# A decoder layer with a mixture of experts: later loads for the first unit, earlier choice of experts, thirteen units ahead of the tiles, and accumulating loads at the end

**Profiler page.** How to read it: one execution, slowest core, us unless ns; L and a number is a source line. 1 busy time by engine, 2 the same in 40 slices (tenths; PEclk the granted TensorE clock), 3 DMA queues, 4 the chain that set the end, 5 groups by cost and what they waited for, 6 DMA issues and landing times. The chain is left out here.

```text
span 1196.0 us, 32794 instructions
## 1 busy us (share of the span) xinstructions
PE 1084.8 (91%) x13012; PEld 1018.3 (85%) x13012; DVE 801.0 (67%) x1367; ACT 625.8 (52%) x1268; POOL 586.1 (49%) x627
## 2 busy tenths in 40 slices
PE   3889999999999999989758993699999999999994
PEld 3678888999998889978758993699999999999994
DVE  1668877877777787757536641377677677776656
ACT  1245455555555556545445331366666666666536
POOL 4243433434443433243210577267676776667745
PEclk9899999999999999989978997799999999999997
DMA  7585455454455444431013422277777887778453
GB/s 204 97 189 110 78 111 121 90 118 112 89 114 125 100 101 99 140 37 46 20 62 117 168 101 100 80 223 219 216 216 225 237 231 222 218 228 242 99 159 141
DMA packets 283927, 167.64 MB, mean 140 GB/s; under 512 B 210064, under 2 KB 255376, under 8 KB 282768
## 3 DMA queue, kind: packets, MB, share of 16 engines
q1 hardware_dynamic: 267888, 144.38, 43.9%
q0 software_dynamic: 14304, 18.69, 7.9%
q10 hardware_dynamic: 1584, 2.49, 0.6%
HBM read 121.66 MB, written 54.15 MB: 147 GB/s over the span
## 5 line engine op out<-in xcount | busy, mean ns | idle before, releaser
L1571 POOL DMA_INDIRECT total_scratch<-kept_late,slot_place x78 | 145.2, 1861 | 85.1 <-DMA total_scratch<-kept_late,slot_place 66.7
L1433 DVE TENSOR_TENSOR prod<-kept_weights,up 128x512 f32<-128x512 f32 x110 | 75.1, 683 | 139.2 <-ACT kept_weights L1274 139.1
L1560 POOL TENSOR_TENSOR act_lo<-prod,act_hi 128x512 fp32r<-128x512 f32 x78 | 121.2, 1582 | 41.5 <-ACT act_hi L1281 41.5
L1258 ACT ACTIVATE we_hi<-w_raw 128x1024 fp32r<-128x1024 f32 x117 | 117.8, 1048 | 23.0 <-DMA w_raw<-in_w_down 22.9
L1274 ACT ACTIVATE kept_weights<-gate 128x512 f32<-128x512 f32 x110 | 64.9, 590 | 110.9 <-PE up L1205 110.8
L677 ACT ACTIVATE p3t<-psum 128x512 f32<-128x512 f32 x128 | 68.7, 596 | 95.7 <-PE psum L526 95.7
L1281 ACT ACTIVATE act_hi<-prod 128x512 fp32r<-128x512 f32 x110 | 69.5, 632 | 90.1 <-DVE prod L1433 88.8
L928 POOL TENSOR_TENSOR ctx_lo<-ctx_t,ctx_hi 128x512 fp32r<-128x512 f32 x16 | 20.6, 1288 | 144.0 <-ACT ctx_hi L587 144.0
L1417 DVE TENSOR_TENSOR we_lo<-w_raw,we_hi 128x1024 fp32r<-128x1024 f32 x60 | 78.2, 1330 | 11.9 <-ACT we_hi L1258 10.4
L848 DVE TENSOR_REDUCE max<-psum 128x16 f32<-128x2048 f32 x32 | 73.3, 2292 | 18.2 <-PE psum L512 18.2
L367 PE MATMUL psum<-kept_room,x_hi 128*128 128x512 f32 (+1 forms) x256 | 63.0, 370 | 18.6 <-POOL x_lo L924 18.6
(11 more groups left out here) (274 smaller groups left out, 3378.3 us busy)
## 6 DMA issues: line engine op xcount, KB each, us to landing
w_raw<-in_w_gate SPq DMA_DIRECT2D x39, 512.0 KB, 3.7
w_raw<-in_w_up SPq DMA_DIRECT2D x39, 512.0 KB, 4.6
w_raw<-in_w_down SPq DMA_DIRECT2D x39, 512.0 KB, 6.4
slots_scratch<-in_empty SPq DMA_DIRECT2D x39, 258.0 KB, 3.5
kept_weights<-slots_scratch SPq DMA_DIRECT2D x39, 258.0 KB, 4.9
x_t<-in_x_t SPq DMA_DIRECT2D x16, 256.0 KB, 3.4
q_scratch<-qk SPq DMA_DIRECT2D x16, 256.0 KB, 2.2
k_scratch<-qk SPq DMA_DIRECT2D x16, 256.0 KB, 2.8
```

The lines of the kernel that those rows point to most:

```text
L1258: act.activation(w_hi[:, kind, :], raw_of(use)[:, kind, :], ACT.Copy).then_inc(w_hi_done, 1)
L1433: dve.tensor_tensor(prod[:, h, :], silu[:, h, :], up[h][:, :], ALU.mult).then_inc(prod_done, 1)
L1560: pool.tensor_tensor(act_lo[:, n % 2, h * FH:(h + 1) * FH, :], prod[:, h, :].rearrange("p (f n) -> p f n", f=FH), act_hi[:, n % 2, h * FH: ...
L1571: pool.indirect_dma_start(out=scratch["total"], out_offset=bass.IndirectOffsetOnAxis(ap=slot_place[:, i % METAS, j:j + 1], axis=0), in_=y_ ...
```

**Starting point.**

| what | value |
| --- | --- |
| time, median of 3 runs | 1196.56 us (1195.3 to 1200.2) |
| profiled execution: its own time, its span | 1197.8 us, 1196.0 us |
| mean granted TensorE clock | 0.962 |
| TensorE busy | 1084.8 us (91%) |
| VectorE, ScalarE, GpSimd busy | 801.0, 625.8, 586.1 us (67%, 52%, 49%) |
| loads of total_scratch at the end, plain: size, time from issue to landing | 1280 KB 5.6 us; two of 1024 KB 10.2 us; 768 KB 12.6 us |
| adds of a tile's rows to total_scratch, indirect, 78 | 6.6 us to landing |

**Task.**

```python
x = _layernorm(x + attn(x))                 # 16 heads
x = _layernorm(x + xattn(ctx, ctx, x))      # one head
x = _layernorm(x + ffn(x))

def ffn(X):                                 # a pre-norm layer of its own
    X = X + attention(rmsnorm(X, norm1_w)) @ wo
    h2 = rmsnorm(X, norm2_w).reshape(B * S, d)
    probs = softmax(h2 @ router_w)          # 8 experts
    topw, topi = top_k(probs, 2)
    combine = sum(one_hot(topi) * softmax(topw)[..., None], axis=1)
    shared = (silu(h2 @ sh_gate) * (h2 @ sh_up)) @ sh_down
    eout = (silu(h2 @ e_gate) * (h2 @ e_up)) @ e_down     # for each expert
    spec = einsum('etd,te->td', eout, combine)
    return X + shared + spec
```

**Change tried.** load_kept is issued two iterations of the drain later. The largest logit, its exponentials and the first choice move ahead of the first unit, and every later step of the routing moves up by a unit or part of one; so does the matrix product that ranks tokens, and the scatters' pacing by gate_up_ready changes. BEFORE goes from 11 to 13, which leaves three units behind the tiles. At the end the pairs in front are no longer loaded into a buffer of their own and added by GpSimd: GpSimd issues DMAs that add total_scratch to acc as they land (accum_op), in four groups, the first of two pairs. FINISHED and NORMALIZED, which say how many pairs are finished between the last units, follow.

```diff
--- before.py
+++ after.py
@@ -39,7 +39,7 @@
 UT = TOK
 FH = FT // 2
 SHARED = B * S // UT
-BEFORE = 11
+BEFORE = 13
 TILES = 2 * B * S // UT + E - 1
 UNITS = SHARED + TILES
 ROWS = TILES * UT
@@ -48,8 +48,8 @@
 ROW = D + 2
 METAS = 4
 KINDS = ("w_gate", "w_up", "w_down")
-FINISHED = (0, 0, 3, 7, 12)
-NORMALIZED = (0, 0, 0, 2, 6)
+FINISHED = (0, 0, 2)
+NORMALIZED = (0, 0, 0)
 
 
 
@@ -344,7 +344,7 @@
                     sp.dma_start(kept["rows"][:, :, 0:D], scratch["h2"][:, 0:GB, :]).then_inc(kept["loaded"], 16)
 
                 for it in range(PAIRS + MAX_LAG):
-                    if it == PAIRS + 1:
+                    if it == PAIRS + 3:
                         load_kept()
                     for job, lag in SCHEDULE["sp"]:
                         if 0 <= it - lag < PAIRS:
@@ -1007,8 +1007,6 @@
         act_hi = sb("act_hi", [P, 2, FT, UT], F32R)
         act_lo = sb("act_lo", [P, 2, FT, UT], F32R)
         y_rows = kept["late"][:, :].rearrange("p (i j d) -> p i j d", i=3, j=2)
-
-        front = w_raw[:, :, :, :].rearrange("p i k n -> p (i k n)")[:, 0:2 * BEFORE * D].rearrange("p (b d) -> p b d", d=D)
         place = sb("place", [P, B])
         slot_weight = sb("slot_weight", [P, METAS, 2])
         slot_place = sb("slot_place", [P, METAS, 2], I32)
@@ -1071,11 +1069,12 @@
 
         scattered = [sem(f"scattered{i}") for i in range(3)]
 
-        TOTALS = [range(BEFORE, PAIRS), *(range(i, min(i + 4, BEFORE)) for i in range(0, BEFORE, 4))]
+        TOTALS = [range(0, 2), range(BEFORE, PAIRS), range(2, 5), range(5, 9), range(9, BEFORE)]
+        total_of = {pair: g for g, pairs in enumerate(TOTALS) for pair in pairs}
         total_loaded = [sem(f"total_loaded{g}") for g in range(len(TOTALS))]
         meta_done = sem("meta_done")
-        combined, var_done, eps_b_done, rstd_b_done, norm_done, out_stored = (
-            sem(n) for n in ("combined", "var_done", "eps_b_done", "rstd_b_done", "norm_done", "out_stored"))
+        var_done, eps_b_done, rstd_b_done, norm_done, out_stored = (
+            sem(n) for n in ("var_done", "eps_b_done", "rstd_b_done", "norm_done", "out_stored"))
 
         KEPT = 16 * (len(KINDS) + 1)
 
@@ -1159,9 +1158,9 @@
 
                 sp.wait_ge(y_added, 16 * 2 * TILES)
                 sp.wait_ge(w_lo_done, split_count(AFTER_TILES - 1, 2))
-                for g, pairs in enumerate(TOTALS):
-                    rows = slice(2 * pairs[0], 2 * pairs[-1] + 2)
-                    sp.dma_start((front if g else acc)[:, rows, :], totals[:, rows, :]).then_inc(total_loaded[g], 16)
+
+                b = slice(2 * BEFORE, B)
+                sp.dma_start(acc[:, b, :], totals[:, b, :]).then_inc(total_loaded[total_of[BEFORE]], 16)
                 for pair in range(PAIRS):
                     sp.wait_ge(norm_done, pair + 1)
                     sp.dma_start(out[:, 2 * pair:2 * pair + 2, :], acc[:, 2 * pair:2 * pair + 2, :]).then_inc(out_stored, 16)
@@ -1234,7 +1233,7 @@
                         pe.wait_ge(rank_read, 1)
                     if n >= 1 and n != AFTER_TILES:
                         down_unit(n - 1)
-                    if n == 1:
+                    if n == 0:
                         pe.wait_ge(loaded, 16 * 3)
                         pe.wait_ge(ones_b_set, 1)
                         pe.wait_ge(chosen_done, 1)
@@ -1291,14 +1290,15 @@
 
                 def route(n):
 
-                    if n == 0:
+                    if n is None:
                         act.wait_ge(route_max, 1)
                         act.activation(pr[:, :, :], logit[:, :, :], ACT.Exp).then_inc(route_exp, 1)
-                    elif n == 1:
+                    elif n == 0:
                         act.wait_ge(ratio_ready, 1)
                         act.activation(rows["ratio"][:, :], rows["ratio"][:, :], ACT.Exp).then_inc(ratio_exp, 1)
 
                 token_hi(0)
+                route(None)
                 for kind in range(3):
                     split(0, kind)
                 for n in range(UNITS):
@@ -1446,7 +1446,7 @@
                         if n < FIRST_TILE:
                             dve.tensor_copy(pair, src).then_inc(down_read, 1)
                         else:
-                            dve.wait_ge(total_loaded[0], 16)
+                            dve.wait_ge(total_loaded[total_of[pair_of(n)]], 16)
                             dve.tensor_tensor(pair, src, pair, ALU.add).then_inc(down_read, 1)
                     else:
                         if i >= 3:
@@ -1458,7 +1458,7 @@
 
                 def moments(pair):
                     if pair < FIRST_TILE:
-                        dve.wait_ge(combined, pair + 1)
+                        dve.wait_ge(total_loaded[total_of[pair]], 16)
                     else:
                         dve.wait_ge(down_read, pair + TILES + 1)
                     for n in range(2 * pair, 2 * pair + 2):
@@ -1472,11 +1472,12 @@
                     for pair in pairs:
                         moments(pair)
 
-                ROUTING = {(0, 0): (largest,), (0, 1): (choose_first,), (1, 0): (choose_second,), (1, 1): (weigh,),
-                           (2, 0): (count_tiles,), (2, 1): (find_slots, place)}
+                ROUTING = {(0, 0): (choose_second,), (0, 1): (weigh,), (1, 0): (count_tiles, find_slots), (1, 1): (place,)}
+                largest()
                 token_lo(0)
                 for kind in range(3):
                     split_lo(0, kind)
+                choose_first()
                 for n in range(UNITS):
                     i = tile_of(n)
                     if n == AFTER_TILES:
@@ -1540,7 +1541,7 @@
 
                 SENDS = [(0, 0), *((g + 1 - which, which) for g in range(GROUPS) for which in range(2) if g + 1 - which < GROUPS)]
                 for k, (g, which) in enumerate(SENDS):
-                    pool.wait_ge(gate_up_ready, 6 + 7 * k // 8)
+                    pool.wait_ge(gate_up_ready, 4 + k)
                     if which == 0:
                         pool.wait_ge(h_loaded[g], 16 if g else KEPT)
                     weights_of_choice(g, which, k)
@@ -1584,6 +1585,13 @@
                 add_tile(TILES - 2)
                 add_tile(TILES - 1)
 
+                pool.wait_ge(y_added, 16 * 2 * TILES)
+                for g, pairs in enumerate(TOTALS):
+                    if pairs[0] < FIRST_TILE:
+                        b = slice(2 * pairs[0], 2 * pairs[-1] + 2)
+                        pool.wait_ge(down_read, pairs[-1] + 1)
+                        pool.dma_start(acc[:, b, :], totals[:, b, :], accum_op=ALU.add).then_inc(total_loaded[g], 16)
+
                 def root(pair):
 
                     n, k = slice(2 * pair, 2 * pair + 4), pair // 2
@@ -1595,14 +1603,8 @@
                     pool.wait_ge(eps_b_done, 2 * k + 2)
                     pool.tensor_tensor(shift[:, n], neg_mean[:, n], rstd[:, n], ALU.mult).then_inc(rstd_b_done, 1)
 
-                for pair in range(PAIRS):
-                    if pair < FIRST_TILE:
-                        both = slice(2 * pair, 2 * pair + 2)
-                        pool.wait_ge(total_loaded[1 + pair // 4], 16)
-                        pool.wait_ge(down_read, pair + 1)
-                        pool.tensor_tensor(acc[:, both, :], front[:, both, :], acc[:, both, :], ALU.add).then_inc(combined, 1)
-                    if pair >= 3 and pair % 2 == 1:
-                        root(pair - 3)
+                for pair in range(0, PAIRS - 2, 2):
+                    root(pair)
                 root(PAIRS - 2)
```

**Predicted.** TensorE was taken as the busiest engine, with the change acting at three places where it waits: -4, -8 and -9 us, summing to -21 us and 1175.5 us, range 1161 to 1190.

**Outcome.** Run time went down by 2.7%.

The kernel after takes 1164.44 us (median of 4 runs, 1163.9 to 1166.4) beside 1196.78 us before on the same chip: ratio 0.9729, 95% interval 0.9705 to 0.9753, 32.3 us less. The profiled execution has a span of 1164.6 us; TensorE's mean granted clock rises from 0.962 to 0.971 and its busy share from 91% to 93%, while its busy time stays (1080.5 us against 1084.8). What went is waiting.

What follows compares the result with a forecast made beforehand.

Steps and rivals of the forecast that it cites:

- The drain of the attention phase: Ten us from 510, TensorE busy only 4.93: first unit's loads issued two iterations later meet idle DMA queues, about -4 us.
- The wait for the routed rows: TensorE idle 730 to 750: two more units fill most of the hole, scatter begins some 10 us sooner, about -8 us.
- The tail: After the last tile's gate and up products: 68.7 us becomes about 59 with two units fewer and accumulating loads, -9 us.
- The way to the other side: Tail: last accumulating group lands 60 us after the adds, tail grows 25 us, about 1209 us; chance of slower 0.08.

**Why the prediction was right, and what it sized too small.**

The kernel went from 1196.8 to 1164.4 us. The main cause, worth about half of the gain, is that two of the shared expert's units were moved from behind the tiles, where TensorE's work stood on the path to the end, to ahead of them, where TensorE had stood still for 27.9 us while tokens were scattered. With everything else of the change in place, eleven units in front took 1180.1 us and thirteen 1164.4: measured against the kernel before beside each, 15.6 and 32.3 us of gain, a difference of 16.7 us. The tiles start at the same time with either number (737.1 and 737.7 us), and the tail behind the last tile is 69.8 us with five units in it and 55.3 with three. A fourteenth unit found no hole, put the tiles off by 7.6 us and took 0.6 us out of the tail. Part of the tail's difference may lie in the finishing order, which had to be chosen anew for five units; another order for them wasn't tried. The other parts: the later loads alone gave 6.0 us, the sooner choice of experts alone 8.4, and the accumulating loads are worth 9.5 us with thirteen units in front. With plain loads of the totals instead, the kernel gained 22.8 us, so that the two units would then be worth some 8 us (an estimate: 22.8 less 6.0 and 8.4); about half of what they gave here hangs on the accumulating loads.

Faster by far more than 0.5% was forecast, 21 us with a range down to 1161; 32.3 were measured, inside the range, 3.4 us from its lower end. Point by point:

- *The drain of the attention phase, -4 us: the mechanism right, the size too small.* The estimate counted only TensorE's stall of 5.07 us on loads that shared the queues with the first unit's 2 MB. The first rows of phase B are turned 9.2 us sooner. The stall had a second price: in the 10 us after it the granted clock was 0.70 before and is 1.00 now, which is worth 3 us (an estimate: 0.30 of 10 us). With the later loads alone the kernel took 6.0 us less (3.7 to 7.7), so at least most of the 4 us was there; how much of the 9.2 us reaches the end is not settled.
- *The wait for the routed rows, -8 us: right.* From the first turned rows to the last tile's products 8.8 us went. The sooner choice of experts alone, with eleven units, gave 8.4 us and left a hole of 18.8 us; from the first scatter to the first tile it took 90 to 91 us in every kernel with eleven or thirteen units in front. That TensorE and the scatter would arrive together held to 0.78 us.
- *The tail, -9 us: right in its parts, too small in its sum.* The adds were said to land 19 us into the tail (19.5), the accumulating loads to take 25 us (21.4, from the first issue at 1129.1 to 1150.5), the rest 14 us (14.1). The tail shrank by 13.4 us. The step that was mis-sized is the 25 us. The doubling in it was right, since the accumulating loads moved 212 GB/s where plain ones moved 419; but 25 us is about twice the 12.6 us to the landing of the last plain load, and 4 MB were on their way in those, where only 3.3 MB now accumulate.
- *The way to the other side, accumulating loads so slow that the kernel ends at 1209 us: not seen.* They are slower, 17.3 us for a megabyte to land against 10.2 for a plain load before. But plain loads with GpSimd's additions, thirteen units and all else kept, gained 22.8 us instead of 32.3: the slower transfer is cheaper than 13 additions of 1.3 us that alternate with roots on one engine. With eleven units the new totals bought nothing that the traces show (tails of 69.8 us with them, 69.1 with plain totals), because TensorE's five units stood on the path then. Thirteen units shorten the tail with plain totals too (63.1 us), so it is the new totals that need the moved units.

One explanation formed after the result fell: that the landing of the totals sets the tail whatever TensorE does, so that eleven units would cost at most 4 us. They cost 16.7 us (32.3 less 15.6). The chain of waits of the kernel after names the load, 19.65 us long, but VectorE waited only 0.7 us for it there: after TensorE's last product, at 1142, VectorE was busy with the moments of pairs that had landed, nearly until the load was there at 1150. The two paths are close to level. With a fourteenth unit in front VectorE waits 10.5 us for the loads; with the units and the new totals but neither of the other two edits it waits 0.2 us, and the chain goes through TensorE's units until 1157.

**What to carry to other kernels.**

When an engine waits in one stage and is on the path in another, look for independent work that can change sides: the gain per moved unit is at most about its time in the late stage (two units of 9.1 us each brought 16.7 here), and it stops when the hole is full, which the wait in the trace ahead of the next stage tells (18.5 us with eleven units, 0.8 with thirteen, 0 with fourteen). A long DMA on the chain of waits isn't yet the bound: look at how long the engine that needs it really stood still (0.7 us for a load of 19.65 us). And a slower transfer that frees an engine can win where that engine's work stands in a line with the finish.

**What the runs showed of the hardware.**

After a long wait TensorE started slow. In the kernel before it idled 27.9 us ahead of the tiles; the granted clock was 0.50 from 740 to 750, the lower of its two levels (1.2 of 2.4 GHz), and the first twelve gate products took 2.56 us against 1.44 later. In the kernel after, with 0.78 us of idle time there, the same twelve took 1.44 us at once. Before, then after, from the chains of waits:

```profile
758.22 2.56 PE gate L1205 x12
```

```profile
738.38 1.44 PE gate L1204 x12
```

Accumulating loads from DRAM moved half the bytes per time of plain ones. In both stretches below the DMA engines are fully busy (the value before the last), with plain loads of the totals in the kernel before, at 419 GB/s, and with accumulating ones alone in the kernel after, at 212:

```profile
1150.00:1156.00 6.00, 6.00 (x52) 6.00 (x52) 2.85 (x5) 2.67 (x6) 0.00 (x0) 1.00 1.00 419
```

```profile
1135.00:1141.00 6.00, 5.38 (x45) 5.21 (x45) 4.22 (x10) 1.43 (x3) 0.00 (x0) 1.00 1.08 212
```

The times to landing, with several loads under way at once, show a factor between 1.4 and 2.0: an accumulating load of 1024 KB took 14.4 to 17.3 us in the kernels here and a plain one 8.8 to 10.4. The Trainium skill, page "Collectives: The Full Stack", section "Part 3: Why 7× under link rate — side-by-side accounting", says of a ReduceScatter among four ranks that its add needs two source reads and so runs at about half the rate of the copies of an AllGather. The factor of 2.0 between 419 and 212 GB/s agrees with that half; whether the second read is its cause here, no run shows.
